# A two-layer modulated transformer on one core: exponentials straight from PSUM and split fp32r projections in the last six layers, with earlier stages joined and rescheduled

## The diff under test

In the windowed layers the projection is computed from operands that are split into a rounded part and a rest, both fp32r, as three products that add up in PSUM. ScalarE makes the rounded parts and GpSimd the rests (VectorE for the first layer); the weights of the next layer are loaded and split by quarters, one in each round. VectorE's reduction now gives the negated maximum, its subtraction is gone, and ScalarE takes the exponential from PSUM with that maximum as its bias, eight times per block over 96 columns. The factor 8 of the scores moves into the table for the queries. VectorE makes the rotation tables of the next layer in the rounds, where before all six were made at the start. The stream rests in DRAM during these layers, comes back late, and the gated result is added and stored by batches in the same stage. All four lists of steps are new.

Ahead of them, the norm, convolutions, linear attention and feed-forward become one nested stage, and so do the norm and causal attention; weights are loaded earlier. Linear attention rotates keys by pairs on VectorE and GpSimd, where TensorE multiplied by rotated sums before, and so needs fewer matmuls; four of its steps move to ScalarE. The feed-forward is pipelined over single batches in place of pairs. Causal attention takes two batches per step and leaves out the masked columns of scores.

```diff
 def windowed_layers(c, out):
-    w_qkv = c.sb("w_qkv", [D, 2, QKV])
+    w_hi = c.sb("w_hi", [D, 2, QKV], F32R)
+    w_lo = c.sb("w_lo", [D, 2, QKV], F32R)
+    x_hi = [c.sb(f"w_xh{j}", [D, N], F32R) for j in range(2)]
+    x_lo = [c.sb(f"w_xl{j}", [D, N], F32R) for j in range(2)]
...
# TensorE, projections
-                    pe.matmul(psP[u % 2][:, :], xs[:, 128 * k:128 * (k + 1)],
-                              w_qkv[:, ds(layer % 2, 1), 512 * at:512 * at + 512], start=True, stop=True).then_inc(s["p"], 1)
+                    terms = ((x_hi, w_hi), (x_lo, w_hi), (x_hi, w_lo))
+                    for n, (x, w) in enumerate(terms):
+                        last = pe.matmul(psP[u % 2][:, :], x[r % 2][:, tt], w[:, layer % 2, ww], start=(n == 0),
+                                         stop=(n == len(terms) - 1))
+                    last.then_inc(s["p"], 1)
# TensorE, scores
-                    c.wait_apart(pe, s["x1"], r * UA + 2 * k)
+                    wait(pe, s["e"], r * UA + 2 * k)
# ScalarE
+                if kind == "xh":
+                    act.activation(x_hi[r % 2][:, :], xs[:, :], ACT.Copy).then_inc(s["xh"], 1)
+                elif kind == "wh":
+                        act.activation(w_hi[:, (layer + 1) % 2, QTR * b:QTR * (b + 1)], w_raw[:, :],
+                                       ACT.Copy).then_inc(s["wh"], 1)
                 elif kind == "Xe":
-                    act.wait_ge(s["x1"], r * UA + 2 * k + 2)
-                    p = pb[k % 2][:, :, WIN * (k % 2):]
-                    act.activation(p, p, ACT.Exp, scale=8.0).then_inc(s["e"], 1)
+                    wait(act, s["pt"], r * UA + 2 * (k - 2) + 2)
+                    act.wait_ge(s["mx"], r * UA + 2 * k + j + 1)
+                    for q in range(4):
+                        last = act.activation(pb[k % 2][:, 4 * j + q, WIN * (k % 2):], psS[j][:, q * KEYS:(q + 1) * KEYS],
+                                              ACT.Exp, bias=mx[:, 4 * j + q:4 * j + q + 1])
+                    last.then_inc(s["e"], 1)
# VectorE
-                elif kind == "Xa":
-                    wait(dve, s["pt"], r * UA + 2 * (k - 2) + 2)
-                    ch.link(dve.tensor_reduce(mx[:, half], sc, AX_X, ALU.max))
-                    dve.tensor_tensor(pb[k % 2][:, half, WIN * (k % 2):], sc, mx[:, half].unsqueeze(2).to_broadcast(
-                        [128, 4, KEYS]), ALU.subtract).then_inc(s["x1"], 1)
+                elif kind == "Xm":
+                    dve.tensor_reduce(mx[:, 4 * j:4 * j + 4], psS[j][:, 0:4 * KEYS].rearrange("p (a b) -> p a b", a=4), AX_X,
+                                      ALU.max, negate=True).then_inc(s["mx"], 1)
...
+                    if layer == DEPTH - 1:
+                        dve.scalar_tensor_tensor(out=hb, in0=hb, scalar=c.mods[:, 1, 5, b:b + 1],
+                                                 in1=x_back[:, b * N:(b + 1) * N], op0=ALU.mult,
+                                                 op1=ALU.add).then_inc(s["y"], 1)
# GpSimd
+                if kind == "xl":
+                    pool.tensor_tensor(x_lo[r % 2][:, :], xs[:, :], x_hi[r % 2][:, :], ALU.subtract).then_inc(s["xl"], 1)
+                elif kind == "wl":
+                        pool.tensor_tensor(w_lo[:, (layer + 1) % 2, QTR * b:QTR * (b + 1)], w_raw[:, :],
+                                           w_hi[:, (layer + 1) % 2, QTR * b:QTR * (b + 1)],
+                                           ALU.subtract).then_inc(s["wl"], 1)
...
 def linear_attention(c):
# TensorE, per layer and batch
-                    for j, kk in enumerate((kc, ks)):
...
-                        last = pe.matmul(psA[u][:, 2 * D:3 * D], kg[u][:, t, :], c.ones_n[:, :],
-                                         start=(t == 0), stop=(t == TILES - 1))
-                    pe.matmul(psA[u][:, 0:D], c.ident[:, :], a12[u][:, 0, :], start=True, stop=False)
-                    pe.matmul(psA[u][:, 0:D], c.rot_t[:, :], a12[u][:, 1, :], start=False, stop=True)
-                    pe.matmul(psA[u][:, D:2 * D], c.rot[:, :], a12[u][:, 0, :], start=True, stop=False)
-                    pe.matmul(psA[u][:, D:2 * D], c.ident[:, :], a12[u][:, 1, :], start=False,
+                        for t in range(TILES):
+                            pe.matmul(psA[u][:, 0:D], kc[u][:, t, :], vv[u][:, t, :], start=(t == 0), stop=(t == TILES - 1))
+                        pe.matmul(psA[u][:, 2 * D:3 * D], ku[u][:, :], c.ones_n[:, :], start=True, stop=True).then_inc(s["a"], 1)
+                        pe.matmul(psA[u][:, D:2 * D], c.rot[:, :], kvm[u][:, 0, :], start=True, stop=True).then_inc(s["r"], 1)
...
 def causal_attention(c):
-                            pe.matmul(psS[u][:, :], qk[u][:, 0, 128 * t:128 * t + 128], qk[u][:, 1, :], start=True,
-                                      stop=True).then_inc(s["sc"], 1)
+                    last = pe.matmul(psS[p][:, j, 0:128 * (t + 1)], q[rows, 128 * t:128 * t + 128], k[rows, 0:128 * (t + 1)],
+                                     start=True, stop=True)
...
-        stages = [lambda: setup(c), lambda: adaln(c, 0, 0), lambda: convolutions(c), lambda: linear_attention(c),
-                  lambda: feed_forward(c), lambda: experts(c), lambda: adaln(c, 1, 0),
-                  lambda: causal_attention(c), lambda: adaln(c, 1, 1), lambda: windowed_layers(c),
-                  lambda: finish(c, out)]
+        stages = [lambda: setup(c), first,
+                  lambda: experts(c), lambda: causal_attention(c),
+                  lambda: adaln(c, 1, 1), lambda: windowed_layers(c, out)]
```

More of the change, by code:

```diff
@@ L112, in sem @@
     def sem(self, name, keep=False):
+        if self.clears and not keep:
+            return self.nc.alloc_semaphore(name)
         return (self.stack if keep else self.stage).enter_context(self.nc.semaphore(name))
@@ L338, in _, with convolutions @@
             ch.end()
-def convolutions(c):
+def convolutions(c, loads):
     nc = c.nc
@@ L349, in convolutions, with weights @@
     b2, gain, shift = (cols[:, G + j:G + j + 1] for j in range(3))
+    s_w = c.sem("c_s_w")
+    def weights(sp):
+        sp.dma_start(w1[:, :, :].rearrange("p k m -> p (k m)"), c.ins["w_conv1"]).then_inc(s_w, 16)
+        sp.dma_start(w2[:, :, :, :].rearrange("p g k m -> p (g k m)"), c.ins["w_conv2"]).then_inc(s_w, 16)
+        sp.dma_start(cols[:, :], c.ins["cols_conv"]).then_inc(s_w, 16)
+    with ExitStack() as inner:
+        outer, c.stage = c.stage, inner
+        adaln(c, 0, 0, weights)
+        c.stage = outer
     hp = [c.sb(f"c_hp{j}", [D, N + K - 1]) for j in range(2)]
@@ L361, in convolutions @@
     psN = [c.ps(f"c_psN{j}") for j in range(2)]
-    s = {k: c.sem("c_s_" + k) for k in ("w", "z", "hp", "c1", "hid", "c2", "y", "tr", "yn", "back", "h")}
+    s = {k: c.sem("c_s_" + k) for k in ("z", "hp", "c1", "hid", "c2", "y", "tr", "yn", "back", "h")}
     s_ch = c.sem("c_s_dve")
@@ L472, in _, with __init__, loads @@
                 norm(b)
-def feed_forward(c):
-    nc = c.nc
[L478 to L491, removed]
+class FeedForwardWeights:
+    def __init__(self, c):
+        self.w1 = c.sb("f_w1", [D, 4 * D])
+        self.w2 = c.sb("f_w2", [D, 4, D])
+        self.cols = c.sb("f_cols", [D, 7])
+        self.sem = c.sem("f_s_w")
+        self.ins = c.ins
+    def loads(self, sp):
+        sp.dma_start(self.w1[:, :], self.ins["w_ff0a"]).then_inc(self.sem, 16)
+        sp.dma_start(self.w2[:, :, :], self.ins["w_ff0b"]).then_inc(self.sem, 16)
+        sp.dma_start(self.cols[:, :], self.ins["cols_ff0"]).then_inc(self.sem, 16)
@@ new lines, in feed_forward @@
+def feed_forward(c, w):
+    nc = c.nc
+    C = 4
+    w1, w2, cols = w.w1, w.w2, w.cols
+    hh = [c.sb(f"f_hh{j}", [D, C, N]) for j in range(2)]
+    y = [c.sb(f"f_y{j}", [D, N]) for j in range(2)]
+    yn = [c.sb(f"f_yn{j}", [128, TILES, D]) for j in range(2)]
+    ya = [c.sb(f"f_ya{j}", [D, N]) for j in range(2)]
+    stats = [c.sb(f"f_stats{j}", [128, TILES, 6]) for j in range(2)]
+    mv = [c.sb(f"f_mv{j}", [128, TILES, 2]) for j in range(2)]
+    rs = [c.sb(f"f_rs{j}", [128, 4, TILES]) for j in range(2)]
+    halves = c.sb("f_halves", [128, TILES])
+    guesses = c.sb("f_guesses", [128, TILES])
+    psC = [c.ps(f"f_psC{j}") for j in range(C)]
+    psY = [c.ps(f"f_psY{j}") for j in range(2)]
+    psN = [c.ps(f"f_psN{j}") for j in range(2)]
+    s = {k: c.sem("f_s_" + k) for k in ("z", "c1", "hh", "o", "y", "tr", "rs", "yn", "back", "ya", "x")}
@@ L500, in _ @@
         @block.tensor
         def _(pe):
[L502 to L529, removed]
@@ new lines, in by_tokens, with by_features @@
+            def by_tokens(b):
+                pe.wait_ge(s["y"], b + 1)
+                wait(pe, s["ya"], b - 1)
+                for t in range(TILES):
+                    tt = slice(128 * t, 128 * t + 128)
+                    last = pe.transpose(psN[b % 2][:, tt], y[b % 2][:, tt], c.ident[:, :])
+                last.then_inc(s["tr"], 1)
+            def by_features(b):
+                pe.wait_ge(s["yn"], b + 1)
```

(164 more changed lines are left out.)

985 lines of the change are left out of this document (534 added, 451 removed), and 3 rows, old and new, of the table ORDER.

## What the kernel has to compute

```python
def reference(...):
    # block 0
    h = layernorm(x) * (1 + ca) + sa
    #   attn0: two depthwise convolutions, norm, 4 layers of linear attention, feed-forward, norm
    x = x + ga * attn0(h)
    x = x + gb * experts(layernorm(x) * (1 + cb) + sb)      # 16 experts, top 4
    # block 1
    h = layernorm(x) * (1 + ca) + sa
    x = x + ga * causal_attention(h)                        # one head, 512 x 512 scores per batch
    h = layernorm(x) * (1 + cb) + sb
    for i in range(6):                                      # the last six layers, 16 heads of 64
        h = attn_layer(shift_tokens(h), ...) + h            # windows of 32 keys back
        h = ffn_layer(shift_tokens(h), ...) + h
    return x + gb * h

def attn_layer(x, Wqkv, qs, ksc, Wo):
    q, k, v = split(x @ Wqkv)                               # 128 -> 3 x 1024
    q, k = rotary(l2norm(q) * qs), rotary(l2norm(k) * ksc)
    sim = where(mask, -big, 8 * einsum('bhwie,bhwje->bhwij', q, k))
    return (softmax(sim) @ v) @ Wo

def linear_attention(x, ...):
    q, k, v = gelu(x @ Wq + bq) + 0.21, gelu(x @ Wk + bk) + 0.21, x @ Wv + bv
    z = 1 / (q . mean(k) + 1e-6)
    kv = einsum('bhnd,bhne->bhde', rope(k), v) / n
    return layernorm(einsum('bhnd,bhde->bhne', rope(q), kv) * z + x, g, bb)
```

## The kernel as it stood

| what | value |
|---|---|
| time, median of 3 runs (lowest to highest) | 2689.11 us (2688.34 to 2694.43) |
| time of the profiled execution | 2680.29 us |
| its span | 2678.5 us |
| TensorE matmul busy | 2447.7 us (91%) |
| VectorE busy | 2219.4 us (83%) |
| ScalarE busy | 1605.5 us (60%) |
| GpSimd busy | 1158.2 us (43%) |
| mean granted TensorE clock | 0.956 |

### Its profile

The page is one execution under the profiler, slowest core; times in us unless marked ns, Lnnn a source line. Parts: engine busy times, 40 slices in busy tenths (PEclk is TensorE's granted clock), DMA queues, the critical chain, the costliest instruction groups (busy, mean ns, idle before and its releaser), DMA issues. The chain is left out here.

```text
span 2678.5 us, 59356 instructions
## 1 busy us (share of the span) xinstructions
PE 2447.7 (91%) x21972; PEld 1600.3 (60%) x21972; DVE 2219.4 (83%) x4875; ACT 1605.5 (60%) x2733; POOL 1158.2 (43%) x996
## 2 busy tenths in 40 slices
PE   6699769999977589999999999999999999999996
PEld 3387447888844256666666666665666666666662
DVE  2488557777766789999999999999999999999972
ACT  2133238888843356666666666666676666666661
POOL 0000000000000576666666666765666666666650
PEclk9799879999977799999999999999999999999996
DMA  1000012211100211111111111121112111111110
GB/s 66 4 7 4 8 42 89 71 71 71 64 1 1 92 27 26 30 50 31 47 31 48 30 47 31 24 54 43 31 31 54 25 47 30 28 31 47 29 27 20
DMA packets 45964, 101.48 MB, mean 38 GB/s; under 512 B 11380, under 2 KB 25268, under 8 KB 42487
## 3 DMA queue, kind: packets, MB, share of 16 engines
q1 hardware_dynamic: 45686, 97.77, 12.7%
HBM read 49.38 MB, written 1.18 MB: 19 GB/s over the span
## 5 line engine op out<-in xcount | busy, mean ns | idle before, releaser
L1551 PE MATMUL w_psP<-w_qkv,w_xs 128*128 128x512 f32 x1152 | 607.9, 611 | 41.8 <-DVE w_bb L1676 28.2
L1751 POOL TENSOR_TENSOR w_ab<-w_ab,w_bb 128x512 f32<-128x512 f32 x384 | 485.7, 1273 | 174.4 <-DVE w_bb L1676 174.4
L1756 POOL TENSOR_TENSOR w_ab<-w_ab,w_nrm 128x512 f32<-128x512 f32 x384 | 395.3, 1043 | 112.7 <-DVE w_nrm L67 112.7
L1761 POOL TENSOR_TENSOR w_pb<-w_pb,w_sm 128x768 f32<-128x768 f32 x192 | 282.1, 1469 | 301.4 <-DVE w_sm L1704 301.4
L1616 ACT ACTIVATE w_sq<-w_psP 128x512 f32<-128x512 f32 x384 | 229.4, 597 | 227.0 <-PE w_psP L1551 158.3
L1675 DVE TENSOR_TENSOR w_ab<-w_psP,w_tabs 128x512 f32<-128x512 f32 x384 | 262.6, 684 | 26.0 <-ACT w_sq L1616 15.2
L1557 PEld LDWEIGHTS w_psT<-tables_all,w_ab 128*128 128x128 f32 x1536 | 181.0, 142 | 170.9 <-issue 118.9
L1644 ACT ACTIVATE w_pT<-w_psA 128x512 f32<-128x512 f32 (+1 forms) x384 | 227.6, 593 | 65.4 <-PE w_psO L1600 41.8
L1676 DVE TENSOR_TENSOR w_bb<-w_psP,w_tabs 128x512 f32<-128x512 f32 x384 | 261.5, 681 | 0.0
L1583 PEld LDWEIGHTS w_psA<-tables_all,w_pb 128*96 128x96 f32 (+1 forms) x1536 | 175.9, 134 | 135.4 <-issue 96.8
L1682 DVE TENSOR_REDUCE w_nrm<-w_sq 128x8 f32<-128x512 f32 x384 | 254.4, 673 | 0.9 <-ACT w_sq L1616 0.9
(11 more groups left out here) (282 smaller groups left out, 4738.1 us busy)
## 6 DMA issues: line engine op xcount, KB each, us to landing
w_v_even<-tables_layer SPq DMA_DIRECT2D x72, 256.0 KB, 3.1
e_gb<-gate_rows SPq DMA_DIRECT2D x16, 1024.0 KB, 4.7
w_qkv<-in_w_qkv SPq DMA_DIRECT2D x6, 1536.0 KB, 8.0
w_v_even<-tables_layer SPq DMA_DIRECT2D x72, 128.0 KB, 3.0
e_raw<-in_w_moe SPq DMA_DIRECT2D x32, 256.0 KB, 5.2
w_v_even<-w_v SPq DMA_DIRECT2D x24, 256.0 KB, 3.2
w_xs<-H SPq DMA_DIRECT2D x168, 32.0 KB, 1.8
w_o<-in_w_o SPq DMA_DIRECT2D x6, 512.0 KB, 3.6
```

The lines of the kernel that those rows point to most:

```text
L1551: pe.matmul(psP[u % 2][:, :], xs[:, 128 * k:128 * (k + 1)], w_qkv[:, ds(layer % 2, 1), 512 * at:512 * at + 512], start=True, stop=True).th ...
L1751: pool.tensor_tensor(a, a, bb[:, i % 2, :], ALU.add).then_inc(s["ad"], 1)
L1756: pool.tensor_tensor(a, a, nrm[k // 2][:, 1, 8 * (i % 8):8 * (i % 8) + 8].unsqueeze(2).to_broadcast([128, 8, DH]), ALU.mult).then_inc(s["n ...
L1761: pool.tensor_tensor(p, p, sm[k % 2][:, :].unsqueeze(2).to_broadcast([128, PAIRS, KEYS]), ALU.mult).then_inc(s["pn"], 1)
```

## A guess before measuring

TensorE and ScalarE were to set the windowed round together, 66 us with waits: 4.6 less times 24 rounds, 110 us. With 40, 45, 25 and 15 us from earlier stages, 235 us less: 2455 us, between 2370 and 2560.

## Measured

New time over old: 0.958, so faster.

The changed kernel takes 2576.82 us (median of 4 runs, 2563.37 to 2583.88) against 2688.73 us: 0.958 of the time before, 95% interval 0.9533 to 0.9626, so 112 us less. The direction was right, the size was not: 2455 us had been predicted, with 2560 us as the upper end of the range.

What follows compares the result with a forecast made beforehand.

Steps and rivals of the forecast that it cites:

- The earlier stages: Ahead of the windowed layers: linear attention 40 us less, causal attention 45, feed-forward 25, loads and store 15.
- The feed-forward's and the loads' terms: Pipelining the feed-forward gives perhaps 25 us; loads placed earlier and the store in the stage give 15 us.
- The step that failed: Windowed layers: TensorE at about 64 us and ScalarE at about 62 set the round together, 66 us with some waits.
- The term for fp32r projections: Windowed layers: three fp32r products at 0.70 us replace an f32 projection of at most 1.05; TensorE loses 5 us per round.
- The term for ScalarE: Windowed layers: small exponentials at 0.30 us each, 19 us, with roundings 21; ScalarE comes to about 62 us per round.
- The case on the other side: Windowed layers: exponentials at 0.47 us each make ScalarE need 72 us, rounds about 75, kernel 2710 us; chance of slower 0.04.

## Afterwards

### Why the prediction was half right

**The main cause of the measured outcome.** The change saves 112 us, and nearly all of it lies ahead of the last six layers: 97 of the 101 us between the profiles, 49 in the linear attention, 35 in the causal attention with the norms around it, 12 in the feed-forward. The windowed layers, for which the prediction had 110 us, gave almost nothing: a round takes 69.7 us on average, where it took 69.4 us, because waits between the engines' lists of steps, 2.5 us per round in the list of DMAs alone, took the place of the work that went. Where the time was won is read from the traces; no run undid the earlier stages one by one.

**The earlier stages: right, a little too high.** 125 us had been forecast (40 for the linear attention, 45 for the causal attention, 25 for the feed-forward, 15 for loads and store), 97 were measured. The linear attention, where ten small products per layer and batch go and TensorE had been full, gave 49, and TensorE's busy time in it fell by the same 49 us (190.6 to 141.7), so this mechanism was right. In the causal attention nothing shows which of the changes gave the 35. The feed-forward's and the loads' terms had been guesses without a row, and the first was too large: 12 of 25. The loads and the store cannot be told apart from the rest; the way to the first round of the windowed layers got 8 us shorter, the end after the last round 2 us.

**The step that failed: that a round is as long as its fullest engine.** The prediction let TensorE fall to 64 us per round and ScalarE rise to 62, added about 2 us for waits and put the round at 66; the engines' fixed lists had no term beyond that. Measured: TensorE at 96% of 69.7 us, VectorE at 84%, ScalarE at 80%. With ScalarE's work cut by 6 us per round (one exponential per 384 columns) the round did not shorten. With two copies issued earlier, and then two of the three fp32r products left out as well, TensorE's busy time fell by another 7 us per round and the round by only 1.3. So the fullest engine does not set the round; each walks a fixed list, and what one list makes another wait for adds to it. Two runs bear on this, one outside the engines' work and one within it:

- *SyncE's queue, 2.5 us per round, about 58 us in all.* SyncE's list of DMAs, a fifth beside the four lists that the section on the change speaks of, is new as well. It has the whole load of the next activations, which waits for the result of an earlier round, ahead of two copies of values that need nothing of it. The list before had such copies between the quarters of a load, and its trace shows no wait for them. Now ScalarE waited up to 3.6 us for the copies to land, VectorE waited for ScalarE up to 4.1 us, and in 8 of the first 21 rounds TensorE stood still for 1.5 to 4.0 us and its clock fell to the 1.2 GHz level. With only those copies moved ahead, the kernel took 2517 us, 60 us less, in a round of 67.2 us; that lies inside the range that had been given. The sum of the prediction looked at compute engines only and had no term for the list that issues DMAs.
- *The softmax's place in the lists.* With the copies moved and the old softmax put back, the round grew from 67.2 to 77.4 us, with 8.9 us more work on VectorE, 4.1 us of a new wait for a buffer and a longer wait of ScalarE. So the new softmax, on which the prediction built, is worth 10 us a round in these lists; in the kernel before, with lists made for it, the old softmax ran in rounds of 69.4 us. How much of that is VectorE's lighter load and how much the shorter chain is not shown, and the rows of the kernel before alone could not give it.

**The term for fp32r projections was mis-sized too: 5 us per round forecast, 0.7 measured.** The prediction priced the f32 product by its records, 1.05 us, and the three fp32r products by the experts' rate, 3 x 0.232 = 0.70 us, and took 5 of the resulting 8.4 us. By starts the f32 product holds TensorE for 0.86 us (median) and the three products for 0.80 us between other work. With one f32 product put back, and the roundings and rests still made, the kernel took 2593 us against 2577, so the three products are worth 16 us. The Trainium skill's page "FP8 and Floating Point Precision", under "TensorE Precision Notes", gives true FP32 four passes through the array; if each fp32r product is one, three of them would cost three quarters, by estimate 0.65 us of the 0.86. The trace has 0.80 us, so the measurement leaves less than the page's four passes would.

**The term for ScalarE was too high, and it did not matter.** Small exponentials from PSUM hold ScalarE for 0.22 us each (four in 0.90 us, by starts), where 0.30 had been estimated and 0.47 feared; ScalarE came to 56 us per round, not 62. The case on the other side, in which they take 72 us and cost all gains, did not occur. Its time of 2710 us was also added up wrongly: 125 us gained and 24 times 4.4 us lost would have given 2670.

**What stays open.** Which wait holds the round at 67.2 us once the copies are moved was not isolated; among ScalarE's and VectorE's waits the largest left in that run's trace are ScalarE's for transposed keys (41.6 us in 600) and VectorE's for the squares (26.8 us). Its chain of work that ended last has no single owner in the middle of the windowed layers either: 34% of it is TensorE's, 33% VectorE's, 13% GpSimd's and 7% ScalarE's. Nor is it known why the last two rounds got 15 us longer, why wider exponentials cost 12 us, or why three fp32r products take 0.80 us here and 0.70 in the experts.

### What to carry to other kernels

When several engines walk fixed lists, freed time can turn into waiting unless the lists, the list that issues DMAs included, let it through: look for a transfer that stands behind another one with an unrelated wait. Take the round from an instruction that occurs once per round before you credit an engine's lighter load, look at the first and last rounds apart, and price an instruction from the next start, since records overlap. The Trainium skill's page "Perfetto Trace Analysis", section "Identifying the Most-Contended Engine", warns that the matmul busy share is no good measure of how close TensorE is to its limit; this case agrees that it is none: at 97.5% busy, 7 us less busy time per round gave 1.3 us.

### What the runs showed of the hardware

The first of three fp32r products of 512 columns costs more among other operations than a product in a row of its kind. In the experts 288 of them fill 67 us, 0.233 us each. In the windowed layers the first of three is followed by the second after 0.31 us, at 1710.90 and 1711.21 us (median 0.33), the others by 0.23 us, so that the lead over one f32 product shrinks to 0.10 us there and 0.06 us by the medians.

A small activation's record (357 ns for 96 columns) is longer than the time that it holds ScalarE in a run of four: the next instruction starts after 0.90 us, 0.22 us each.

Stops of TensorE of a few us went with a lower clock. In 8 of the first 21 rounds of the windowed layers of the changed kernel the granted clock fell to the 1.2 GHz level for 3.4 to 6.8 us, beside waits of TensorE of 1.5 to 4.0 us; some waits, of 1.9 us for one, did not lower it. With the two copies moved ahead TensorE had no wait of over 1 us in these rounds and the clock stayed at the 2.4 GHz level.
